# Attention in a three-part transformer kernel: single-bank rings of three, an exponential for each head, and batches written out

## What was changed

Eight banks are dealt out anew. Scores get a ring of three single banks instead of two pairs, pieces a ring of three instead of two, and the two accumulating banks stay. Each head's score has its own semaphore count, its own exponential and its own wait for the exponential three heads back. In a step, TensorE's order was scores of two heads for the next step, pieces, scores of the other two, pieces, value weighing, pieces, sum weighing, pieces. It becomes: this step's fourth head, pieces, the next step's first head, pieces, its second head, pieces, value weighing, its third head, pieces, sum weighing, pieces. The share of a step's pieces in each slot goes from 1, 3, 4, 4 to 2, 3, 3, 2, 2 twelfths. On every engine the hardware loop over batches becomes straight code with constant counts.

```diff
-SLOTS = (0, 1, 4, 8, 12)
+SLOTS = (0, 2, 5, 8, 10, 12)
+RING = 3
...
-        s_bank = [psum[:, 0:2], psum[:, 2:4]]
-        w_bank = [psum[:, 4], psum[:, 5]]
+        s_bank = [psum[:, i] for i in range(RING)]
+        w_bank = [psum[:, RING + i] for i in range(RING)]
...
         def t_bank(i):
-            return (psum[:, 2], psum[:, 3], psum[:, 0], psum[:, 1])[i % 4]
+            return (s_bank[1], s_bank[2], s_bank[0], w_bank[2])[i % 4]
...
-        def each_batch(engine, body):
-            with engine.Fori(0, nbatch - 1) as b:
+        def each_unit(body):
+            for b in range(nbatch):
                 for g in range(NG):
                     body(Unit(b, g))
-            for g in range(NG):
-                body(Unit(nbatch - 1, g))
...
-                    place(u.plus(2), u.at(2 * NS, 2 * NS))
+                    place(u.plus(2), u.at(GH * NS, GH * NS))
...
             def exps(u, t):
                 first = first_query(t)
-                for hp in range(2):
-                    act.wait_ge(s_filled, u.at(2 * NS, 2 * t + hp + 1))
-                    if hp == 0 and t >= 2:
+                for h in range(GH):
+                    n = GH * t + h
+                    act.wait_ge(s_filled, u.at(GH * NS, n + 1))
+                    if h == 0 and t >= 2:
 
                         act.wait_ge(pv_done, u.at(NS, t - 1))
-                    nc.scalar.activation(probs[:, t % 2, 2 * hp:2 * hp + 2, first:QB], s_bank[hp][:, :, first:QB],
+                    nc.scalar.activation(probs[:, t % 2, h, first:QB], s_bank[n % RING][:, first:QB],
                                          ACT.Exp, scale=SCALE).then_inc(exp_done, 1)
...
-                if c >= 2:
-                    pe.wait_ge(mx_read, u.at(NP, c - 1))
+                if c >= RING:
+                    pe.wait_ge(mx_read, u.at(NP, c - RING + 1))
...
-            def scores(u, t, hp):
+            def score(u, t, h):
...
-                if t > 0:
-
-                    pe.wait_ge(exp_done, u.at(2 * NS, 2 * t + hp - 1))
+                if n >= RING:
+
+                    pe.wait_ge(exp_done, u.at(GH * NS, n - RING + 1))
...
-                    pe.wait_ge(exp_done, u.at(2 * NS, 2 * t + 2))
+                    pe.wait_ge(exp_done, u.at(GH * NS, GH * t + GH))
...
-                scores(u, 0, 0)
-                scores(u, 0, 1)
+                for h in range(RING):
+                    score(u, 0, h)
                 for t in range(NS):
 
-                    if t + 1 < NS:
-                        scores(u, t + 1, 0)
+                    score(u, t, RING)
                     pieces(u, t, 0)
                     if t + 1 < NS:
-                        scores(u, t + 1, 1)
+                        score(u, t + 1, 0)
                     pieces(u, t, 1)
+                    if t + 1 < NS:
+                        score(u, t + 1, 1)
+                    pieces(u, t, 2)
                     weigh(u, t, pv_bank)
-                    pieces(u, t, 2)
+                    if t + 1 < NS:
+                        score(u, t + 1, 2)
+                    pieces(u, t, 3)
                     weigh(u, t, den_bank)
-                    pieces(u, t, 3)
+                    pieces(u, t, 4)
```

More of the change, by code:

```diff
@@ L1130, in attention_phase @@
         den = sb("den", [P, 2, QB], F32)
-        s_bank = [psum[:, 0:2], psum[:, 2:4]]
-        w_bank = [psum[:, 4], psum[:, 5]]
+        s_bank = [psum[:, i] for i in range(RING)]
+        w_bank = [psum[:, RING + i] for i in range(RING)]
         pv_bank, den_bank = psum[:, 6], psum[:, 7]
         def t_bank(i):
-            return (psum[:, 2], psum[:, 3], psum[:, 0], psum[:, 1])[i % 4]
+            return (s_bank[1], s_bank[2], s_bank[0], w_bank[2])[i % 4]
         def v_bank(i):
-            return psum[:, 2 + i % 2]
+            return s_bank[1 + i % 2]
         def qk_bank(f):
-            return (psum[:, 2], psum[:, 3]) if f == 0 else (w_bank[0], w_bank[1])
+            return (s_bank[1], s_bank[2]) if f == 0 else (w_bank[0], w_bank[1])
         zeroed = sem("zeroed")
@@ L1187, in exists @@
         def exists(u):
-            return not (isinstance(u.b, int) and u.b >= nbatch)
-        def each_batch(engine, body):
-            with engine.Fori(0, nbatch - 1) as b:
+            return u.b < nbatch
+        def each_unit(body):
+            for b in range(nbatch):
                 for g in range(NG):
                     body(Unit(b, g))
-            for g in range(NG):
-                body(Unit(nbatch - 1, g))
         x_in = x_src.rearrange("(b t p) d -> b p t d", p=P, t=ST)
@@ L1205, in wqk_load @@
             def wqk_load(u):
-                if u.g or not isinstance(u.b, int):
+                if u.b or u.g:
                     sp.wait_ge(qk_filled, u.at(4, 0))
@@ L1212, in load_batch @@
             def load_batch(b):
-                if not isinstance(b, int):
+                if b > 0:
                     sp.wait_ge(xt_turned, b * ST)
@@ L1277, in _ @@
             place_mrow(U0)
-            each_batch(sp, body)
+            each_unit(body)
             sp.wait_ge(y_stored[0], 16 * NG * nbatch + 1)
@@ L1331, in _ @@
             mix(U0.plus(2))
-            each_batch(pool, body)
+            each_unit(body)
         @block.scalar
@@ L1358, in mrow_copy @@
                 act.wait_ge(mrow_stored, u.at(16, 0))
-                nc.scalar.copy(mrow[:], s_bank[0][0:GH * ST, 0, 0:P]).then_inc(mrow_copied, 1)
+                nc.scalar.copy(mrow[:], s_bank[0][0:GH * ST, 0:P]).then_inc(mrow_copied, 1)
             def exps(u, t):
                 first = first_query(t)
-                for hp in range(2):
-                    act.wait_ge(s_filled, u.at(2 * NS, 2 * t + hp + 1))
-                    if hp == 0 and t >= 2:
+                for h in range(GH):
+                    n = GH * t + h
+                    act.wait_ge(s_filled, u.at(GH * NS, n + 1))
+                    if h == 0 and t >= 2:
                         act.wait_ge(pv_done, u.at(NS, t - 1))
-                    nc.scalar.activation(probs[:, t % 2, 2 * hp:2 * hp + 2, first:QB], s_bank[hp][:, :, first:QB],
+                    nc.scalar.activation(probs[:, t % 2, h, first:QB], s_bank[n % RING][:, first:QB],
                                          ACT.Exp, scale=SCALE).then_inc(exp_done, 1)
@@ L1417, in _ @@
             mrow_copy(U0)
-            each_batch(act, body)
+            each_unit(body)
         @block.vector
@@ L1471, in piece_max @@
                 dve.wait_ge(mx_filled, u.at(NP, c + 1))
-                nc.vector.tensor_reduce(mxp[:, h, c % len(PIECES):c % len(PIECES) + 1], w_bank[c % 2][:, 0:k1 - k0], AX.X,
+                nc.vector.tensor_reduce(mxp[:, h, c % len(PIECES):c % len(PIECES) + 1], w_bank[c % RING][:, 0:k1 - k0], AX.X,
                                         ALU.max).then_inc(mx_read, 1)
@@ L1542, in _ @@
             rope(U0.plus(2), True)
-            each_batch(dve, body)
+            each_unit(body)
         @block.tensor
@@ L1559, in project_v @@
                     pe.wait_ge(v_ready, b * ST + (i - 1))
-                elif i == 0 and isinstance(b, int):
+                elif i == 0 and b == 0:
                     pe.wait_ge(wv_loaded, 16)
@@ L1585, in piece @@
                     pe.wait_ge(placed, u.at(96, 96))
-                if c >= 2:
-                    pe.wait_ge(mx_read, u.at(NP, c - 1))
+                if c >= RING:
+                    pe.wait_ge(mx_read, u.at(NP, c - RING + 1))
                 diag = k1 == (i + 1) * P
-                bank = w_bank[c % 2]
+                bank = w_bank[c % RING]
                 if diag:
@@ L1598, in turn_mrow @@
                 pe.wait_ge(mneg_ready, u.at(1, 1))
-                nc.tensor.transpose(s_bank[0][0:GH * ST, 0, 0:P], mneg[:].rearrange("p h i -> p (h i)"),
+                nc.tensor.transpose(s_bank[0][0:GH * ST, 0:P], mneg[:].rearrange("p h i -> p (h i)"),
                                     ident[:]).then_inc(mrow_turned, 1)
@@ L1610, in pieces @@
                     piece(u.plus(1), c)
-            def scores(u, t, hp):
+            def score(u, t, h):
                 qb, kt = STEPS[t]
                 first = first_query(t)
-                if t == 0 and hp == 0:
+                n = GH * t + h
+                bank = s_bank[n % RING]
+                if n == 0:
                     pe.wait_ge(mrow_placed, u.at(16, 16))
-                if t == 0 and hp == 1 and exists(u.plus(2)):
+                if n == 1 and exists(u.plus(2)):
                     pe.wait_ge(qk_read, u.plus(2).at(2, 1))
-                if t > 0:
-                    pe.wait_ge(exp_done, u.at(2 * NS, 2 * t + hp - 1))
+                if n >= RING:
+                    pe.wait_ge(exp_done, u.at(GH * NS, n - RING + 1))
                 diag = kt * P >= qb * QB
                 if diag:
[L1626 to L1633, removed]
+                    nc.tensor.matmul(bank[:, first:first + P], ident_b[:], hide_q[:], start=True, stop=False,
+                                     skip_group_check=True)
```

(5 more changed lines are left out.)

## The program it belongs to

```python
x = x + 0.5 * ffn(layernorm(x))
x = x + attention(layernorm(x))
x = x + 0.5 * ffn(layernorm(x))

# attention: 16 heads of 32
q, k, v = split_heads(x @ wq.T), split_heads(x @ wk.T), split_heads(x @ wv.T)
q, k = rope(q), rope(k)
scores = einsum('bhqd,bhkd->bhqk', q, k) * 32 ** -0.5
scores = where(upper_triangle, -inf, scores)
y = einsum('bhqk,bhkd->bhqd', softmax(scores), v)
return y.transpose(0, 2, 1, 3).reshape(b, t, 512) @ wo.T
```

## The kernel as it stood

| what | value |
|---|---|
| median of three runs | 3914.17 us |
| the profiled execution: its time, its span | 3919.73 us, 3918.0 us |
| mean granted TensorE clock | 0.897 of full speed |
| TensorE matmul busy | 3351.2 us (86%) |
| VectorE busy | 2192.5 us (56%) |
| ScalarE busy | 1353.5 us (35%) |
| GpSimd busy | 975.4 us (25%) |

### Profiler output for the unedited kernel

One profiled execution on the slowest core, in us unless ns is written; L12 is line 12 of the kernel. 1 busy time (PEld: TensorE's weight loads), 2 busy tenths in 40 slices (PEclk: granted clock), 3 DMA queues, 4 the chain that ended last, 5 costly groups with the idle time before them and its releaser, 6 DMA issues. The chain is left out here.

```text
span 3918.0 us, 61412 instructions
## 1 busy us (share of the span) xinstructions
PE 3351.2 (86%) x20954; PEld 2185.4 (56%) x20954; DVE 2192.5 (56%) x4479; ACT 1353.5 (35%) x2396; POOL 975.4 (25%) x926
## 2 busy tenths in 40 slices
PE   5639996899899999999999989989998677738998
PEld 3438885545545544544544554554553455528887
DVE  7666665465465465465456455455545244465665
ACT  5513332143343243243243243243233333313333
POOL 4325552211112111111111111111110222214554
PEclk6769998799999899999999899899999778869999
DMA  8623332523423323423422432332332444312331
GB/s 285 231 30 100 108 100 84 165 84 96 124 85 97 112 82 89 134 82 90 133 82 84 121 99 85 99 118 88 101 87 52 148 152 150 129 12 90 109 102 48
DMA packets 196029, 417.98 MB, mean 107 GB/s; under 512 B 39750, under 2 KB 48966, under 8 KB 195680
## 3 DMA queue, kind: packets, MB, share of 16 engines
q1 hardware_dynamic: 166592, 346.36, 30.1%
q0 software_dynamic: 29120, 67.45, 5.5%
HBM read 267.79 MB, written 174.33 MB: 113 GB/s over the span
## 5 line engine op out<-in xcount | busy, mean ns | idle before, releaser
L1472 DVE TENSOR_REDUCE att_mxp<-banks 128x1 f32<-128x512 f32 (+3 forms) x1536 | 798.1, 551 | 826.7 <-PE banks L1593 820.2
L1368 ACT ACTIVATE att_probs<-banks 128x1024 f32<-128x1024 f32 (+3 forms) x768 | 589.2, 810 | 841.2 <-PE banks L1630 839.5
L1593 PE MATMUL banks<-att_ks,att_qs 96*128 96x512 f32 (+3 forms) x1536 | 632.1, 451 | 37.9 <-DVE att_mxp L1472 35.4
L1593 PEld LDWEIGHTS banks<-att_ks,att_qs 96*128 96x128 f32 x1536 | 324.3, 211 | 363.8 <-DVE att_mxp L1472 337.9
L1630 PE MATMUL banks<-att_qs,att_ks 97*128 97x512 f32 (+3 forms) x1536 | 458.8, 394 | 0.0
L1311 POOL TENSOR_TENSOR att_ra<-att_ra,att_roped_hi 128x512 fp32r<-128x512 f32 x128 | 161.1, 1281 | 849.6 <-ACT att_roped_hi L1353 849.6
L1650 PE MATMUL banks<-att_probs,att_v 128*32 128x512 f32 (+3 forms) x3072 | 354.7, 536 | 0.3 <-ACT att_acc L1376 0.3
L1650 PE MATMUL banks<-att_probs,att_ones 128*32 128x512 f32 (+3 forms) x3072 | 351.9, 533 | 0.0
L1591 PEld LDWEIGHTS banks<-att_hide_k,att_ident_b 128*128 128x128 bf16 x1024 | 103.0, 101 | 407.9 <-issue 157.8
L1591 PE MATMUL banks<-att_hide_k,att_ident_b 128*128 128x128 bf16 x1024 | 247.0, 241 | 89.2 <-DMA att_ks<-rope_tmp 82.4
L1317 POOL TENSOR_TENSOR att_acc<-att_acc,att_den 128x512 f32<-128x512 f32 x64 | 82.2, 1285 | 937.2 <-DVE att_den L1489 937.2
(11 more groups left out here) (224 smaller groups left out, 5690.7 us busy)
## 6 DMA issues: line engine op xcount, KB each, us to landing
att_qs<-rope_tmp SPq DMA_DIRECT2D x96, 512.0 KB, 6.9
att_ks<-rope_tmp SPq DMA_DIRECT2D x96, 512.0 KB, 12.7
ffn_route_x<-x SPq DMA_DIRECT2D x32, 1024.0 KB, 6.6
x_rows<-ffn_route_x SPq DMA_DIRECT2D x32, 1024.0 KB, 6.5
att_wqk<-weight_parts SPq DMA_DIRECT2D x32, 1024.0 KB, 14.1
rope_tmp<-att_roped_hi SPq DMA_DIRECT2D x64, 512.0 KB, 3.0
rope_tmp<-att_ra SPq DMA_DIRECT2D x64, 512.0 KB, 3.1
att_xt<-x SPq DMA_DIRECT2D x16, 1024.0 KB, 16.9
```

The source lines that it names most:

```text
L1368: nc.scalar.activation(probs[:, t % 2, 2 * hp:2 * hp + 2, first:QB], s_bank[hp][:, :, first:QB], ACT.Exp, scale=SCALE).then_inc(exp_done, 1)
L1472: nc.vector.tensor_reduce(mxp[:, h, c % len(PIECES):c % len(PIECES) + 1], w_bank[c % 2][:, 0:k1 - k0], AX.X, ALU.max).then_inc(mx_read, 1)
L1593: nc.tensor.matmul(bank[:, 0:k1 - k0], qs[0:3 * HD, u.g % 2, h, i * P:(i + 1) * P], ks[0:3 * HD, u.g % 2, h, k0:k1], start=not diag, stop= ...
```

## On the chip

The edit cost 0.87% of the run time.

The changed kernel takes 3940.07 us, the median of 15 runs (3918.34 to 3953.53), against 3906.92 us for the kernel before on the same chips. The ratio is 1.0087, with a 95% interval of 1.0071 to 1.0102: about 0.9% slower, where 2.6% faster was forecast.

A forecast was written before the change was run, and what follows sets the result against it. TensorE's order, its matmuls and waits for banks, was taken to set attention's time. Sum: 3914 - 102 - 5 - 3 + 10 = about 3814 us; predicted 3812 us, 8 times in 10 between 3765 and 3885.

The forecast's parts named there:

- The third piece bank and the even spread: Full-width attention steps: removes most of 0.66 us of idle weight loads, say 0.4 us a step, about 102 us in all.
- The pieces ahead of the first unit: The 48 pieces before the first unit, alternating with their reads alone: about 5 us gained.
- Straight code: Batches written out, mostly constants in place of register sums: a few us gained, 3 us in the sum.
- One exponential for each head: ScalarE: each pair costs 168 ns more, absorbed except in narrow first steps; 0.3 us in each of 32 units, 10 us lost.
- The stop for the placed keys: TensorE's wait for the placed keys, 82 us in 16 stops, starts at the end of the unit before and stays.
- The way to slower that was named: Fourth head's score in its own step: weighing waits for its exponential, 0.5 us a step, 192 us, about 4000 us; slower 0.08.

## Looking back

### Why the prediction was wrong

The forecast was 3812 us: full-width steps shorter by 0.4 us thanks to the third piece bank (102 us), a few us each for the pieces ahead of the first unit and for straight code, 10 us lost in narrow steps. It came out at 3940 us, against 3907 us for the kernel before on the same chips.

**The main cause** is the new order of a step. The step of the forecast that failed is that its sum took this order as an even spread of pieces that only wins; the one way to lose by it that was named was left out of the sum. With straight code and an exponential for each head already in, order and shares of pieces alone took the kernel from 3899.86 to 3992.39 us, 92 us slower. In a unit that ran wholly at the full clock that is 2.03 us: 1.27 us over its first six steps, all but one of these narrow, and 0.27 us in each of the last five, of full width, less 0.57 us elsewhere. The line in it that could be singled out is the third head's score, which now stands between the two weighings: moved ahead of them in the changed kernel, with nothing else touched, it gave 3894.46 us, 46 us less than 3940.07 us. In the full-width steps, where pieces lie between the weighings anyhow, it costs nothing (27.48 and 27.46 us for steps 6 to 11). In narrow steps, and in the last unit, the two weighings had followed each other and shared their ends; parted, the weighings and the score take 1.05 us in place of 0.91 us in step 0. In step 4, where TensorE waits for the sums to be copied, the same score ahead of the weighings falls into the wait; behind the first weighing it comes on top. Together these were most of the 0.74 us that the moved score gave back in a unit at full clock. Which part of the order costs the other 1.3 us wasn't separated: the fourth head's score at the head of its own step, the scores dealt out singly, or the shares of pieces.

**The third piece bank and the even spread: mis-sized.** They were put at 0.4 us a full-width step. The waits for banks that the forecast counted, 0.39 and 0.27 us, were real, and idle time of the pieces' loads behind VectorE fell from 338 to 27 us. But four full-width steps went from 19.85 to 19.32 us, 0.13 us each and not 0.4. The forecast took a single step of 5.17 us as the rule, while those around it took 5.05, 4.94 and 4.69 us; and it counted an idle weight load as lost time, while part of it lies under the streaming of the matmul before and about half of it went over to the mask's load (128.5 to 293.6 us). Five full steps in 31 units at 0.13 us are 20 us. The bank and the spread work against each other: with the third bank alone taken away from the changed kernel it took 4008.51 us, 68 us more, and a full-width step 5.09 us for 4.69. So the bank is worth the forecast's 0.40 us a step, but the new order without it costs 0.27 us a step (4.82 to 5.08 us). That the bank's part meets the forecast's 0.4 us doesn't bear the forecast out, which took the figure from the old order and counted bank and spread together as a gain.

**The pieces ahead of the first unit: right.** They were to give about 5 us. Attention's first score starts at 761.5 us in the changed kernel, at 767.8 us in the kernel before and at 768.5 us in the changed kernel with two piece banks, so 6 to 7 us.

**Straight code: mis-sized.** It was put at 3 us and is worth 40 us (3867.46 us for the kernel before with the batches written out). At the head of six of the seven passes of the loop ScalarE stood 2.1 to 2.4 us and loaded its table for 1.28 us, and TensorE's weight load stood 3.0 to 3.3 us behind it. During or right after that stop the granted clock fell to 1.2 GHz for 6.8 or 10.2 us, so the stop cost twice. From its first score to its first piece such a unit took 10.9 to 12.7 us, 5.9 us in straight code and 5.7 us in the changed kernel. The forecast looked at steps in the middle of a unit and at no edge of the loop.

**One exponential for each head: mis-sized.** It was read rightly that a pair costs about 170 ns more and that ScalarE has room on average. The loss was put at 10 us, by 0.3 us in each unit, and is 32 us by the medians (3867.46 to 3899.86 us, the order unchanged) and 20 us by a unit at full clock, 0.64 us in each of 31. It falls in the narrow steps, of the second query block too and not only of the first.

**The stop for the placed keys: right.** TensorE's wait for them was to stay as it was: 82.4 us before, 80.5 us after.

**The way to slower that was named: wrong in the main.** It was that the fourth head's score in its own step makes the weighing wait for its exponential, 0.5 us in every step, 192 us in all. What TensorE's waits show in its place are 19.9 us for the copied sums, once a unit. But with all scores a step ahead (four score banks, two piece banks) the wait went and the kernel took 4041.53 us, 49 us more than with the fourth head in its own step (3992.39 us). The unit at full clock won 0.44 us by it, 14 us over 31 units.

**The clock, not in the forecast.** Attention spent 310.6 us at 1.2 GHz before, 249.2 us with straight code alone, 358.4 us after the change. In the changed kernel the same unit of two batches took 62.42 us with 6.8 us at 1.2 GHz and 65.42 us with 13.7 us, so about 0.44 us for each; by that estimate the 109 us between the last two are 48 us of the 77 us by which attention is longer than with straight code alone. The rest is 0.52 us in each of 31 units at the full clock (59.00 to 59.52 us), 16 us, and about 10 us in the last unit (33.01 to 42.72 us). These are figures of one profiled execution each. The granted clock over all executions agrees: 0.907 with straight code alone and 0.897 after the change, about 92 us more at 1.2 GHz over the whole kernel, or some 40 us. What brings a stretch at 1.2 GHz in the new order wasn't isolated. It doesn't follow TensorE's waits alone: the third piece bank took waits away, and the granted clock is 0.901 without it and 0.897 with it. So the 49 us that were lost with all scores a step ahead (443.7 us at 1.2 GHz against 273.1 us) can be laid to the lower clock, but why the clock was lower stays open.

### What to carry to other kernels

When a change deals the same matmuls out anew, price every new neighbour on TensorE from the rows and put it into the sum, above all where a matmul on tiles of 32 columns meets one on the full array, and do it in the narrowest steps and at TensorE's waits too, where nothing covers the gap. Judge the gain of a bank by the period of several steps in a row, not by the idle time printed before a weight load, and apart from the order that it comes with: here one took 0.40 us off a step and the other put 0.27 us on. Look at the edges of a hardware loop: the engine with table functions may pay there in each pass, and TensorE's clock can fall with it.

### What the runs showed of the hardware

- A narrow weighing (128 columns, tiles of 128 by 32) took 0.36 us before a full-array matmul could start and 0.24 us before another weighing could.
- Each pass of the hardware loop but the first cost ScalarE 2.1 to 2.4 us without work and a table load of 1.28 us, though the last function before the edge and the first after it are served by one table in straight code. TensorE stood about 3 us behind it, and in all six passes 6.8 or 10.2 us at 1.2 GHz came with that stop. Writing seven passes out saved 40 us.
- 6.9 us more at 1.2 GHz made the same unit 3.0 us longer (65.42 against 62.42 us). Between kernels that do the same arithmetic in another order, time at the lower clock in attention went from 222 to 444 us in the profiled executions, and the granted clock over all executions from 0.904 to 0.887.
